# Node update, norms, weights and tables between the message layers of a graph network, as one pipelined stage

**Profiler page.** One profiled execution on the slowest core, in us unless ns is written; L12 is line 12 of the kernel. 1 busy time (PEld: TensorE's weight loads), 2 busy tenths in 40 slices (PEclk: granted clock), 3 DMA queues, 4 the chain that ended last, 5 costly groups with the idle time before them and its releaser, 6 DMA issues. The chain is left out here.

```text
span 3945.8 us, 95951 instructions
## 1 busy us (share of the span) xinstructions
PE 3197.3 (81%) x24126; PEld 2862.7 (73%) x24126; DVE 2502.5 (63%) x7008; ACT 1669.3 (42%) x3639; POOL 1362.5 (35%) x1403
## 2 busy tenths in 40 slices
PE   1609999869937999997499999848999993398888
PEld 0406777558734999997199999827999993398666
DVE  4757888643456666665666666566666666697453
ACT  1315555445012555554055555414555551375000
POOL 0002222100002666673066677505676671000000
PEclk9558898889978999998699999979999996699899
DMA  0005666556514777774277777616777771321434
GB/s 26 1 5 170 212 210 212 180 186 236 187 32 121 214 213 214 213 214 113 65 215 215 213 215 214 176 30 185 213 215 213 213 215 30 86 90 45 151 130 155
DMA packets 468365, 615.81 MB, mean 156 GB/s; under 512 B 52756, under 2 KB 407887, under 8 KB 468171
## 3 DMA queue, kind: packets, MB, share of 16 engines
q1 hardware_dynamic: 403272, 426.45, 36.1%
q0 software_dynamic: 61280, 167.27, 15.4%
q10 hardware_dynamic: 3744, 21.28, 1.3%
HBM read 510.65 MB, written 104.16 MB: 156 GB/s over the span
## 5 line engine op out<-in xcount | busy, mean ns | idle before, releaser
L1439 POOL DMA_INDIRECT l_msg_got<-send_rows,l_msg_idx x1272 | 1217.6, 957 | 793.9 <-issue 527.1
L1534 PE MATMUL l_msg_ps<-l_w,l_msg_hid_t 128*128 128x128 f32 x4992 | 658.1, 275 | 0.0
L1574 ACT ACTIVATE l_msg_hid_t<-l_msg_ps 128x512 f32<-128x512 f32 x627 | 374.7, 598 | 641.3 <-PE l_msg_ps L1525 585.9
L1534 PEld LDWEIGHTS l_msg_ps<-l_w,l_msg_hid_t 128*128 128x128 f32 x4992 | 610.6, 191 | 0.0
L1519 PE MATMUL l_msg_ps<-l_msg_edge,l_we_h 128*128 128x256 f32 x2508 | 603.0, 303 | 0.0
L1467 DVE TENSOR_TENSOR l_msg_msg_b<-l_msg_ps,l_b 128x256 f32<-128x256 f32 x624 | 265.0, 425 | 327.8 <-PE l_msg_ps L1534 321.0
L1214 PE MATMUL l_spread_ps<-l_spread_parts,l_spread_at 125*125 125x384 bf16 x2500 | 431.0, 332 | 29.0 <-DMA l_spread_at<-a_cols 22.6
L1480 DVE TENSOR_TENSOR l_agg<-l_agg,l_msg_ps_a 125x256 f32 x627 | 264.1, 421 | 287.0 <-issue 287.0
L1519 PEld LDWEIGHTS l_msg_ps<-l_msg_edge,l_we_h 128*128 128x128 f32 x2508 | 433.2, 191 | 0.0
L1566 ACT CAST l_msg_near<-l_recv_hl 125x512 fp32r x630 | 390.5, 620 | 94.2 <-issue 40.4
L1513 PE MATMUL l_msg_ps<-ident,l_msg_got 128*128 128x128 f32 x2508 | 379.8, 274 | 43.2 <-DMA l_msg_got<-send_rows,l_msg_idx 43.2
(11 more groups left out here) (320 smaller groups left out, 4948.5 us busy)
## 6 DMA issues: line engine op xcount, KB each, us to landing
l_msg_edge<-edges SPq DMA_DIRECT2D x636, 256.0 KB
l_spread_at<-a_cols SPq DMA_DIRECT2D x75, 800.0 KB, 4.4
edges<-encode_both SPq DMA_DIRECT2D x100, 500.0 KB, 6.4
l_msg_rel_b<-rel_rows SPq DMA_DIRECT2D x636, 64.0 KB
encode_raw<-in_edge_attr SPq DMA_DIRECT2D x100, 250.0 KB
l_msg_got<-send_rows,l_msg_idx POOLq DMA_INDIRECT x1272
a_cols<-l_spread_at ACTq DMA_DIRECT2D x25, 800.0 KB, 8.5
l_spread_a<-a_rows SPq DMA_DIRECT2D x25, 782.0 KB, 8.6
```

What stands on the lines that cost most here:

```text
L1439: pool.indirect_dma_start(got[m][:, h, :], None, p_dram, bass.IndirectOffsetOnAxis(ap=idx[m][:, h:h + 1], axis=0)).then_inc(gathered[m], 16)
L1534: ins = nc.tensor.matmul(ps2[q][:, h, 0:D], hid_t[q][:, c, h * 128:(h + 1) * 128], M.w2[:, c, :], start=(c == 0), stop=(c == 1))
L1574: nc.scalar.activation(hid_t[q][:, :, :], ps1[q][:, :, :], ACT.Relu).then_inc(relu1, 1)
```

**Starting point.**

| | before |
|---|---|
| median of 3 runs | 3950.05 us |
| profiled execution: its own time / its span | 3947.57 / 3945.8 us |
| TensorE matmul busy | 3197.3 us (81%), 24126 instructions |
| TensorE weight load busy | 2862.7 us (73%) |
| VectorE busy | 2502.5 us (63%), 7008 instructions |
| ScalarE busy | 1669.3 us (42%), 3639 instructions |
| GpSimd busy | 1362.5 us (35%) |
| mean granted TensorE clock | 0.897 of full speed |

**Task.**

```python
n = _layer_norm(gelu(nodes @ w_node + b_node), ln_n_scale, ln_n_offset)
e = _layer_norm(gelu(edges @ w_edge + b_edge), ln_e_scale, ln_e_offset)
for l in range(3):
    x = concatenate([n[senders], n[receivers], e], axis=-1)
    m = relu(x @ msg_w1[l] + msg_b1[l])
    m = relu(m @ msg_w2[l] + msg_b2[l])
    agg = segment_sum(m, receivers, num_segments=N)
    upd = concatenate([n, agg], axis=-1) @ upd_w[l] + upd_b[l]
    upd = _layer_norm(upd, ln_scale[l], ln_offset[l])
    n = n + upd
return n
...
x = x + L1(h, edge_attr, ...)
h = maximum(_layernorm(x), 0.0)      # input of the third graph layer (attend)
```

**Change tried.** One function `turn_nodes` takes the place of the blocks between the message layers, of those ahead of the first, and of those behind the last. Its stages (transpose, multiply, bias, statistics, centre, apply, transpose back, tables) are unrolled over the 25 windows with fixed leads and lags, with one semaphore per stage. The power for 1/sqrt runs on batches of five windows. The receiver table no longer gets the message bias: the bias, with the edge norm's offset folded in, is now a per-partition bias of the relu in the message loop, which becomes two activations of half the width. The offset of the layer norm of the update is added to the nodes at the head of the message layer. The sums `agg` are transposed by two accumulating matmuls in place of one addition on VectorE and one transpose. Behind the last message layer the sum with `x`, its norm and the relu run in the same stages.

```diff
+def unrolled(count, stages):
+    for turn in range(-max(lead for lead, _ in stages), count - min(lead for lead, _ in stages)):
+        for lead, f in stages:
+            if 0 <= turn + lead < count:
+                f(turn + lead)
+def reach(eng, sem, n):
+    if n > 0:
+        eng.wait_ge(sem, n)
+BATCH = 5
+def turn_nodes(nc, ctx, K, name, M, n, t, lin, bias, scale, offset=None, agg_lin=None, message=None, h=None):
...
+    first, last = agg_lin is None, message is None
+    LAG = 12 if first else 10
+    FAR = LAG + 10
...
+        def _(sp):
...
+                for w in range(W):
+                    sp.wait_ge(sent, w + 1)
+                    sp.dma_start(p_dram[w * R:(w + 1) * R, :], M.send[:, w, :]).then_inc(stored, 16)
...
+        @block.tensor
+        def _(pe):
+            def turn(w):
+                b = w % 2
+                reach(pe, copied, w - 1)
+                if first:
+                    pe.wait_ge(staged, w + 1)
+                    ins = nc.tensor.transpose(ps_t[b][:, 0:R], rows[b][:, :], K.ident[0:R, 0:R])
+                else:
+                    for k in two:
+                        ins = nc.tensor.matmul(ps_t[b][:, 0:R], M.agg[:, w, k, :], K.ident[0:R, 0:R], start=k == 0, stop=k == 1)
+                ins.then_inc(turned, 1)
+            def multiply(w):
+                b = w % 2
+                pe.wait_ge(copied, w + 1)
+                reach(pe, biased, w - 1)
+                if first:
+                    ins = nc.tensor.matmul(ps_o[b][0:R, 0:D], col[b][:, :], w_sb[:, :], start=True, stop=True)
+                else:
+                    nc.tensor.matmul(ps_o[b][0:R, 0:D], M.n_t[:, w, :], w_sb[:, :], start=True, stop=False)
+                    ins = nc.tensor.matmul(ps_o[b][0:R, 0:D], col[b][:, :], w_agg[:, :], start=False, stop=True)
+                ins.then_inc(product, 1)
...
+            def turn_back(w):
+                b = w % 2
+                pe.wait_ge(applied, w + 1)
+                reach(pe, nodes_copied, w - 1)
+                nc.tensor.transpose(ps_n[b][:, 0:R], n[:, w, :], K.ident[0:R, 0:R]).then_inc(nodes_turned, 1)
+            def table(w):
+                b = w % 2
+                if w == 0:
+                    pe.wait_ge(b1_made, 1)
+                pe.wait_ge(nodes_copied, w + 1)
+                reach(pe, sent, w - 1)
+                reach(pe, lowered, w - 1)
+                nc.tensor.matmul(ps_tab[b][0:R, 0:2 * H], M.n_t[:, w, :], M.w_sr[:, :], start=True, stop=True).then_inc(tabled, 1)
+            pe.wait_ge(lin_in, 16 * len(lin_loads))
+            stages = [(1, turn), (0, multiply)]
+            if not last:
+                stages += [(0, offsets), (1 - LAG, turn_back), (-LAG, table)]
+            unrolled(W, stages)
+        @block.scalar
+        def _(act):
+            def copy_col(w):
+                b = w % 2
+                act.wait_ge(turned, w + 1)
+                reach(act, product, w - 1)
+                nc.scalar.activation(col[b][:, :], ps_t[b][:, 0:R], ACT.Relu if first else ACT.Copy).then_inc(copied, 1)
...
+            def copy_nodes(w):
+                act.wait_ge(nodes_turned, w + 1)
+                nc.scalar.copy(M.n_t[:, w, :], ps_n[w % 2][:, 0:R]).then_inc(nodes_copied, 1)
+            def take_table(w):
+                b = w % 2
+                act.wait_ge(tabled, w + 1)
+                nc.scalar.copy(M.recv_hl[:, w, 0, :], ps_tab[b][0:R, H:2 * H]).then_inc(high, 1)
+                nc.scalar.copy(M.send[:, w, :], ps_tab[b][0:R, 0:H]).then_inc(sent, 1)
...
+            stages = [(1, copy_col)]
+            if first:
+                stages += [(-1, gelu)]
+            stages += [(-FAR, relu)] if last else [(1 - LAG, copy_nodes), (-LAG, take_table)]
+            unrolled(W, stages)
+        @block.gpsimd
+        def _(pool):
...
+            def root(k):
+                batch = slice(k * BATCH, (k + 1) * BATCH)
+                pool.wait_ge(varied, k + 1)
+                nc.gpsimd.tensor_tensor(rstd[:, batch], var[:, batch], power[:, :], ALU.pow).then_inc(rooted, 1)
...
+            unrolled(W // BATCH, [(0, root), (-2, root_x)] if last else [(0, root)])
+        @block.vector
+        def _(dve):
...
+            def add_bias(w):
+                if w == 0:
+                    dve.wait_ge(lin_in, 16 * len(lin_loads))
+                dve.wait_ge(product, w + 1)
+                nc.vector.tensor_tensor(t[:, w, :], ps_o[w % 2][0:R, 0:D], bias_sb[0:R, :], ALU.add).then_inc(biased, 1)
+            def take_stats(w):
+                dve.wait_ge(gelued if first else biased, w + 1)
+                nc.vector.bn_stats(stats[:, w, :], t[:, w, :]).then_inc(stated, 1)
+            def aggregate(w):
+                dve.wait_ge(stated, w + 1)
+                nc.vector.bn_aggr(mv[:, w, :], stats[:, w, :]).then_inc(aggregated, 1)
+                if w % BATCH == BATCH - 1:
+                    batch = slice(w + 1 - BATCH, w + 1)
+                    dve.wait_ge(aggregated, w + 1)
+                    nc.vector.tensor_scalar(var[:, batch], mv[:, batch, 1:2].rearrange("p w a -> p (w a)"), LN_EPS, None,
+                                            ALU.add).then_inc(varied, 1)
...
+            def centre(w):
+                dve.wait_ge(aggregated, w + 1)
+                nc.vector.scalar_tensor_tensor(out=t[:, w, :], in0=t[:, w, :], scalar=mv[:, w, 0:1], in1=scale_sb[0:R, :],
+                                               op0=ALU.subtract, op1=ALU.mult).then_inc(centred, 1)
+            def apply(w):
+                dve.wait_ge(centred, w + 1)
+                dve.wait_ge(rooted, w // BATCH + 1)
+                nc.vector.scalar_tensor_tensor(out=n[:, w, :], in0=t[:, w, :], scalar=rstd[:, w:w + 1],
+                                               in1=offset_sb[0:R, :] if first else n[:, w, :],
+                                               op0=ALU.mult, op1=ALU.add).then_inc(applied, 1)
+            def take_low(w):
+                dve.wait_ge(high, w + 1)
+                dve.wait_ge(sent, w + 1)
+                nc.vector.tensor_tensor(M.recv_hl[:, w, 1, :], ps_tab[w % 2][0:R, H:2 * H], M.recv_hl[:, w, 0, :].bitcast(F32),
+                                        ALU.subtract).then_inc(lowered, 1)
...
+            stages = [(3, normalise)] if first else []
+            stages += [(2 - LAG, centre), (0, add_bias), (2 - LAG, apply)]
+            stages += [(-2, take_stats), (-3, aggregate)] if first else [(-1, take_stats), (-2, aggregate)]
+            if last:
+                stages += [(1 - LAG, add_x), (-LAG, take_stats_x), (-1 - LAG, aggregate_x), (1 - FAR, norm_x)]
+            else:
+                stages += [(0, prepare), (-1 - LAG, take_low)]
+            unrolled(W, stages)
...
+def messages(nc, ctx, K, name, M, p_dram, edges, rel_rows, nodes, offset):
...
+            sp.dma_start(offset_sb[:, :], offset.partition_broadcast(128)).then_inc(offset_in, 16)
...
+            dve.wait_ge(offset_in, 16)
+            nc.vector.tensor_tensor(nodes[:, :, :], nodes[:, :, :], offset_sb[0:R, :].unsqueeze(1).to_broadcast([R, W, D]),
+                                    ALU.add).then_inc(shifted, 1)
             groups(dve, step)
+            dve.wait_ge(shifted, 1)
...
             def relu_hidden(g, q):
                 at_least(act, first, g + 1)
                 at_least(act, second, g)
-                nc.scalar.activation(hid_t[q][:, :, :], ps1[q][:, :, :], ACT.Relu).then_inc(relu1, 1)
+                for c in two:
+                    ins = nc.scalar.activation(hid_t[q][:, c, :], ps1[q][:, c, :], ACT.Relu, bias=M.b1[:, c:c + 1])
+                ins.then_inc(relu1, 1)
...
             for l in range(3):
+                upd = io["L1_gnn_upd_w"][l]
                 with Scope(nc) as ctx:
+                    messages(nc, ctx, K, f"l1_msg{l}", M, p_dram, edges, rel_rows, n_sb, io["L1_gnn_ln_offset"][l])
+                    if l < 2:
+                        turn_nodes(nc, ctx, K, f"l1_upd{l}", M, n_sb, t_sb, upd[0:D, :], io["L1_gnn_upd_b"][l], io["L1_gnn_ln_scale"][l],
+                                   agg_lin=upd[D:2 * D, :], message=message(l + 1))
+                    else:
+                        turn_nodes(nc, ctx, K, f"l1_upd{l}", M, n_sb, t_sb, upd[0:D, :], io["L1_gnn_upd_b"][l], io["L1_gnn_ln_scale"][l],
+                                   agg_lin=upd[D:2 * D, :], h=t_sb)
+        with outer, Scope(nc) as ctx:
+            attend(nc, ctx, K, t_sb, io["L2_gnn_W"], a_dram, s_dram)
```

More of the change, by code:

```diff
@@ L1310, in _ @@
                 link(nc.vector.tensor_tensor(add_to[:, :, :], add_to[:, :, :], out[:, :, :], ALU.add))
-def gelu_nodes(nc, ctx, K, t):
-    with Part(nc, "gelu", ctx) as p:
-        done = p.sem("done")
-        block = p.block()
+def unrolled(count, stages):
[6 more added lines that the diff above has]
+        eng.wait_ge(sem, n)
@@ new lines, with offsets @@
+BATCH = 5
[3 more added lines that the diff above has]
+    FAR = LAG + 10
+    with Part(nc, name, ctx) as p:
+        two = range(2)
```

(163 more changed lines are left out.)

**After the run.** New time over old: 0.9482, so faster.

The changed kernel takes 3747.72 us (median of 4 runs, 3742.43 to 3751.70) against 3952.55 us for the kernel before on the same chip: a ratio of 0.9482, 95% interval 0.9469 to 0.9494, or 205 us less. 3828 us were predicted, with a range of 3790 to 3872.

What follows compares the result with a forecast made beforehand. Dependence, not any engine, was taken to bound the stretches. Two middle stretches at 44 us less, entry 32 and last 12 gave 132 us; with up to 10 us against, net about 122: 3828 us, range 3790 to 3872.

Steps and rivals of the forecast that it cites:

- What bounds the place: Outside the message loops: dependence bounds the kernel, no engine; a middle stretch lasts 131.43 us with TensorE busy 57.83.
- The relief of VectorE: Between message layers: staging copies, two of four table operations and wide passes leave VectorE, about 40 us less.
- for the root: Between message layers: the wait for the root of the norm, one of the serial block waits, put at 5.35 us.
- The middle stretch: Between two message layers: load, filling turns, 25 turns and ending sum to 88 us, 44 us less, twice.
- 25 turns of about 2.4 us: In a middle stretch: price per turn from 57.83/25, which is 2.3, with the PE as the slowest engine.
- Entry and last stretch: Before the first and behind the last message layer: entry about 100 us, 32 less; last about 80, 12 less.
- The shift of the nodes: Head of each message layer: adding the norm's offset, a 3.5 us VectorE pass, costs up to 10 us in three layers.
- Two activations for one: Message loop: two half-width activations add some 0.24 us of ScalarE in each of 627 groups; TensorE should not feel it.
- The fear: Message loop: ScalarE's chain holds TensorE up, 627 x 0.24 = 150 us, total about 3978 us; chance of slower 0.04.
- Moving copies to ScalarE: Tables between message layers: two of four table operations go from VectorE to ScalarE, within the about 40 us off VectorE.

**Why the prediction was right in kind and too small in size.**

**The main cause of the outcome.** The kernel gained 205 us because work between the message layers that stood in line is no longer in line. With the changed stages pulled apart again step by step, the time came back in pieces: 53 us when the first half (transpose, multiply, bias, statistics) and the second (centre, apply, transpose back, tables) no longer overlap and the power of all 25 windows stands in line between them, 41 us when centre and apply also are a pass of their own, 25 us when the message weights are also loaded only after that pass, and 3 us, within the spread of the runs, when VectorE then also copies the tables. That form took 3870.0 us. The other 86 us to its kernel before (3956.4 us) are the blocks as they were written: in one middle stretch 15.7 us in the tables, where VectorE ran five operations per window in a register loop and the window took 1.9 us against 1.3, 10.2 us in norm and apply, 4.3 us from the weights to the first table, less 3.1 us elsewhere. (The pieces add up to 208 us and not 205, as the kernel before took 3956.4 us beside this run and 3952.6 beside the changed kernel.) The runs do not tell how much of the 86 us is the dropped addition and staging copy, the loop, or the ends of the blocks. Nor do they part the order of the work from TensorE's clock, which was granted 0.72 in the first middle stretch before and 0.88 after. The overlap of the two halves by itself was a quarter of the gain.

**What bounds the place: right.** The prediction said that dependence and no engine bounded the stretches (131 us with TensorE busy 58). The middle stretches now take 69.6 and 71.5 us with TensorE busy 51.1 and 52.3. The relief of VectorE was sized well too: about 40 us were forecast, and its busy time in the first middle stretch fell by 43.7 us. One wait was named loosely: of the 5.35 us "for the root", 4.4 are the power itself, and the rest is the end of one block and the start of the next.

**The middle stretch: the step that failed.** The sum was 10 us for the load, ten filling turns of 1.2 us, "25 turns of about 2.4 us", and 6 us to the gathers, 88 us in all. Measured in the first stretch: 12.4 us, 11.0 us, 40.8 us and 5.4 us, 69.6 in all. Three terms were near; the 60 us of the 25 turns were 40.8. Two errors are in it. The price of a turn came from dividing TensorE's busy time in the old stretch, 57.83 us, by 25 windows and rounding 2.3 up to 2.4; a full turn took 1.86. The update was priced well by it: 21.8 us over 25 windows is 0.87, and the new turn spends 0.88 on it. The tables were not. In the old ones TensorE was busy 32.4 us, 1.30 a window, and packed behind other matmuls the same transpose and table cost 0.97 from start to start. The old kernel's TensorE timeline shows why (start, length, instruction):

```profile
1929.83 0.33 PE L1098 MATMUL l_tables_ps_t<-ident,l_tables_rows 125*128 125x125 f32 x1 [0.64 <-DVE l_tables_rows L1072]
1929.99 1.04 PE L1104 MATMUL l_tables_ps_o<-l_w_sr,l_tables_turned 128*125 128x512 f32 x2
1932.06 0.33 PE L1098 MATMUL l_tables_ps_t<-ident,l_tables_rows 125*128 125x125 f32 x1 [1.03 <-DVE l_tables_rows L1072]
```

Each window's pair stands alone between waits, so its last matmul is counted with its whole listed length: 1.20 us for a pair at the full clock. The windows at the lower clock, about 2 us each, bring the mean to 1.30. A further 0.15 us per window was the preparation of the message weights, 3.6 us that occur once. And the last eleven turns have no update any more: they took 14.8 us, 1.35 us each, and not the full price. The first error is worth (2.4 - 1.86) x 14 = 8 us per stretch, the second (2.4 - 1.35) x 11 = 12 us.

**Entry and last stretch: the same error.** About 100 us were forecast for the entry, the same 88 and the first norm; it took 72.6, with full turns of about 1.6 us and, at the end, turns of about 1.2. A cut of 12 us was forecast for the last stretch; it was 27. The last had been put at VectorE's 60 us plus load and fill, near the 57.7 us for which VectorE was busy in the old one; in the new one it was busy 46 us. Most operations of 128 columns start there 0.18 to 0.27 us after one another where each is listed with 0.25 to 0.34, so that their listed lengths add up to 65 us: a sum of listed lengths is too high on VectorE too. Together the three kinds of stretch gave 211 us where 132 were forecast.

**The shift of the nodes: right.** Up to 10 us were allowed for adding the norm's offset at the head of each message layer; the three layers grew by 7.9 us. The first bias of the first message layer comes 15.2 us after the first gather, against 11.8 us before the change. The VectorE timelines of the changed kernel (first two lines) and of the kernel before:

```profile
1200.56 3.49 DVE L1733 TENSOR_TENSOR l_n<-l_n,l_msg_offset 125x3200 f32<-125x3200 f32 x1 [3.46 <-DMA l_msg_offset<-in_L_gnn_ln_offset]
1203.97 0.42 DVE L1697 TENSOR_TENSOR l_msg_msg_b<-l_msg_ps,l_b 128x256 f32<-128x256 f32 x1
...
1254.16 0.42 DVE L1467 TENSOR_TENSOR l_msg_msg_b<-l_msg_ps,l_b 128x256 f32<-128x256 f32 x1 [3.48 <-PE l_msg_ps L1534]
```

That delay of 3.4 us covers the growth of 2.0 to 3.1 us per layer. The pass was not taken out in a run of its own.

**Two activations for one: right.** The fear was that two half-wide relus per group would hold TensorE up, 150 us in all. The sum reckoned 0.24 us more per group, and so it came: 627 groups kept ScalarE busy for 527.1 us with them and 374.7 before, 0.84 against 0.60 us each. Each of the two is listed with 471 ns and not with the 418 of the sum, but they overlap by about 0.1 us. ScalarE went from 339 to 375 us of the first message layer. TensorE is busy 579.5 of 590.4 us and the layers grew by no more than their late start.

**Moving copies to ScalarE.** The prediction counted it as relief for VectorE and gave it no price. With the two copies back on VectorE, one turn later, the kernel took 3792.5 us, 45 us more, and VectorE was busy 30.0 of 32 us in the full turns. Put back in the same turn, it took 3832.3 us, since they then closed a ring between table matmul and VectorE, and in its gaps TensorE's clock fell to half. With all stages apart the copies cost 3 us: in these runs VectorE's relief was worth something only where VectorE was the longest of a turn.

**What to carry to other kernels.**

Price a planned pipeline from the distance between starts of back-to-back instructions, never from busy time divided by the count, and count filling, full and emptying turns each at its own price. When small serial blocks are merged, most of the gain can come from passes and loads that vanish into the turns and from the blocks as they were written, here three quarters together, and only little from the overlap of two halves that lean on the same engine. Where a copy that frees a PSUM bank is moved to another engine, look whether it closes a ring there: on VectorE, where the subtraction that TensorE waits for stands behind it, it cost 40 us more in the same turn than one turn later, while on ScalarE it could stay in the same turn.

**What the runs showed of the hardware.**

TensorE's clock follows how the stages are arranged: with the same matmuls, the emptying turns were granted 1.00 in the changed kernel and 0.50 where each table matmul waited 1.1 us for VectorE, and the pair of table matmuls took 1.09 and 2.04 us. With waits of 0.64 us in turns of 1.84 us it stayed at 1.00. The two levels make a wait in a ring cost twice: 1.16 us idle became a turn that is 0.94 us longer still.

The power for 1/sqrt on GpSimd took 4.4 us for 25 columns and 1.17 us for 5, so five batches cost 1.5 us more in sum, and stayed hidden behind the turns; one batch stood in the way for its 4.4 us.
